# Part of the gathered rows made by one-hot products on TensorE in layers 2 and 3 of a graph network

**Profile.** One profiled execution on the slowest core, in us unless ns is written; L12 is line 12 of the kernel. 1 busy time (PEld: TensorE's weight loads), 2 busy tenths in 40 slices (PEclk: granted clock), 3 DMA queues, 4 the chain that ended last, 5 costly groups with the idle time before them and its releaser, 6 DMA issues. The chain is left out here.

```text
span 4770.4 us, 65864 instructions
## 1 busy us (share of the span) xinstructions
PE 2446.3 (51%) x10228; PEld 1834.5 (38%) x10229; DVE 2215.0 (46%) x8954; ACT 1460.8 (31%) x4384; POOL 3213.6 (67%) x3356
## 2 busy tenths in 40 slices
PE   6444444444267777777734444444454445444443
PEld 6334343434133344343433333333332344444443
DVE  3333333334556666666773222222234445555555
ACT  1344444445066666666620000000013111111111
POOL 4577777775377777777317777777742777777773
PEclk6555555555578888888865555555567555555555
DMA  6333333334223333333212212221121333333332
GB/s 137 101 107 108 108 107 108 107 101 88 64 73 81 82 81 81 82 81 81 35 28 53 53 53 53 53 53 53 53 31 54 83 82 82 82 81 82 82 82 40
DMA packets 170811, 362.98 MB, mean 76 GB/s; under 512 B 61226, under 2 KB 88050, under 8 KB 170110
## 3 DMA queue, kind: packets, MB, share of 16 engines
q0 software_dynamic: 107392, 225.56, 21.3%
q1 hardware_dynamic: 63101, 134.62, 8.8%
HBM read 321.25 MB, written 39.49 MB: 76 GB/s over the span
## 5 line engine op out<-in xcount | busy, mean ns | idle before, releaser
L349 POOL DMA_INDIRECT gath<-table,idx_ring x1536 | 1469.6, 957 | 489.3 <-issue 424.9
L349 POOL DMA_INDIRECT A<-table,idx_ring x1536 | 1475.4, 961 | 468.0 <-issue 429.3
L829 PE MATMUL ps<-weighted,onehot 128*128 128x133 f32 (+2 forms) x4160 | 1156.4, 450 | 352.9 <-DVE onehot L546 181.5
L727 DVE TENSOR_TENSOR A<-A,ps 128x133 f32 (+3 forms) x1664 | 595.2, 358 | 1413.9 <-PE ps L829 796.6
L829 PEld LDWEIGHTS ps<-weighted,onehot 128*128 128x128 f32 x4160 | 896.3, 295 | 537.5 <-issue 354.0
L546 DVE TENSOR_SCALAR onehot<-iota_row,dst_step 128x128 f32<-128x128 f32 x2932 | 653.6, 292 | 82.8 <-issue 74.4
L495 ACT COPY weighted<-weights 128x20 f32<-128x20 f32 (+2 forms) x520 | 108.7, 211 | 1145.0 <-PE ps L829 1133.5
L249 POOL DMA_INDIRECT gath<-table,idx_step x128 | 124.4, 972 | 463.7 <-DMA table<-hs 168.2
L829 PE MATMUL ps<-gath,onehot 128*128 128x128 f32 x832 | 211.7, 436 | 332.6 <-DMA gath<-table,idx_ring 268.5
L829 PE MATMUL ps<-A,onehot 128*128 128x128 f32 x832 | 212.9, 438 | 314.2 <-DMA A<-table,idx_ring 290.6
L485 ACT COPY idx_ring<-idx_step 128x32 int32 (+1 forms) x104 | 22.6, 218 | 1056.8 <-DMA A<-table,idx_ring 485.3
(11 more groups left out here) (379 smaller groups left out, 3092.0 us busy)
## 6 DMA issues: line engine op xcount, KB each, us to landing
A<-hot_rows SPq DMA_DIRECT2D x52, 512.0 KB, 3.6
dst_hi<-hot_rows SPq DMA_DIRECT2D x52, 512.0 KB
gath<-table,idx_ring POOLq DMA_INDIRECT x1536
A<-table,idx_ring POOLq DMA_INDIRECT x1536
A<-dst_rows SPq DMA_DIRECT2D x26, 512.0 KB, 5.7
dst_hi<-dst_rows SPq DMA_DIRECT2D x26, 512.0 KB
hot_rows<-A SPq DMA_DIRECT2D x26, 512.0 KB
hot_rows<-dst_hi SPq DMA_DIRECT2D x26, 512.0 KB, 3.0
```

What stands on the lines that cost most here:

```text
L349: pool.indirect_dma_start(ring[q][:, s, 0:width], None, table, bass.IndirectOffsetOnAxis(ap=idx_ring[:, q, s:s + 1], axis=0)).then_inc(row ...
L727: dve.tensor_tensor(a, a, ps[:, (h % DEPTH) * GPH + g, 0:W], ALU.add).then_inc(flushed, 1)
L829: mm = pe.matmul(ps[:, (h % DEPTH) * GPH + j // GROUP, 0:W], hots[s], rhs, start=(j % GROUP == 0), stop=(j % GROUP == GROUP - 1))
```

**Starting point.**

| what | value |
|---|---|
| time, median of 3 runs (range) | 4774.34 us (4774.2 to 4784.92) |
| the profiled execution's own time | 4772.16 us |
| its span | 4770.4 us |
| mean granted TensorE clock | 0.608 |
| TensorE matmul busy | 2446.3 us (51%) |
| TensorE weight load busy | 1834.5 us (38%) |
| VectorE busy | 2215.0 us (46%) |
| ScalarE busy | 1460.8 us (31%) |
| GpSimd busy | 3213.6 us (67%) |
| indirect gathers in the bodies' loops | 3072 |

**Computes.**

```python
edge_index = jnp.stack([src, dst])
h = relu(layernorm(x)); x = x + L0(h, ...)   # softmax over edges, 1 head
h = relu(layernorm(x)); x = x + L1(h, ...)   # GAT, 3 heads, edge features
h = relu(layernorm(x)); x = x + L2(h, ...)
h = relu(layernorm(x)); x = x + L3(h, ...)
...
# L2: the sum over the edges, before eight weight matrices
agg = segment_sum(h[src] * norm, dst, num_segments=N)
# L3: 8 heads of 16 features, softmax weights shifted by one global maximum
s = leaky_relu(scores_src[src] + scores_tgt[tgt], 0.2)
e = exp(s - max(s))
att = e / (segment_sum(e, tgt, N)[tgt] + 1e-16)
out = segment_sum(p[src] * att[:, :, None], tgt, num_segments=N)
```

**Change tried.** In each looped body of layers 2 and 3, the first steps of hand 0 (three in layer 2, two in layer 3) of the body after next are no longer gathered by GpSimd. They are made on the core. The table stays in SBUF as three bfloat16 parts (`triple`). For such a step VectorE compares the sources with the numbers of all 25 blocks of nodes (one instruction of 128x3200 elements), TensorE multiplies the 25 one-hot blocks with the table's blocks (25 bfloat16 matmuls of 384 or 408 columns into one bank), and VectorE adds the three parts into the ring. The sources come as float rows from DRAM, spread to all partitions (`src_rows`, written once in the prologue). Layer 3's table moves from `tab` to `tab3`. A new `rest` and the parts are made at the start of each of the two loops, and `turn_top3` writes to another bank. The core of the diff:

```diff
+PICKS = {0: 0, 1: 0, 2: 3, 3: 2}
...
+        tab3 = A3[:, STEPS * KW - NB * RW:].rearrange("p (b w) -> p b w", w=RW)
...
+            PN = PICKS[L]
+            PICK_HANDS = HANDS // PN // 2 * 2 if PN else 0
+            if PN:
+                rest = hs[:] if L == 2 else tab3 if L == 3 else tab[:, :, 0:width]
...
+                pick_hots = [pick_home[:, j * NP // 2:(j + 1) * NP // 2].bitcast(BF16).rearrange("p (b e) -> p b e", e=P) for j in range(2)]
+                pick_banks = (4, 5) if L == 2 else (4, 4)
+            def landed(i, q, h):
+                made = PN if h == 0 else 0
+                return (i - q) * (8 * (HAND - made)) + 16 * HAND
...
-                            for j in range(HAND):
+                            for j in range(PN if h == 0 else 0, HAND):
                                 s = h * HAND + j
                                 pool.indirect_dma_start(ring[q][:, s, 0:width], None, table,
...
+                    def load_src(i, q):
+                        first = i * BODY
+                        rows = src_rows[first:first + PN, :] if isinstance(first, int) else src_rows[bass.ds(first, PN), :]
+                        sp.dma_start(pick_src[q], rows.rearrange("s e -> (s e)").unsqueeze(0).broadcast_to([P, PN * P])).then_inc(src_in[q], 16)
...
+                    if PN and L:
+                        for j in range(3):
+                            if j:
+                                act.wait_ge(part_left, j)
+                            act.copy(triple[:, :, j, :], rest).then_inc(part_cut, 1)
...
+                    if PN and L:
+                        for j in range(2):
+                            dve.wait_ge(part_cut, j + 1)
+                            dve.tensor_tensor(rest, rest, triple[:, :, j, :], ALU.subtract).then_inc(part_left, 1)
+                    def pick_hots_of(i, q, k):
+                        if k == 0:
+                            dve.wait_ge(src_in[q], (i + 2 - q) * 8)
+                        dve.wait_ge(picked, i * PN + (k - 1 + 2))
+                        row = pick_src[q][:, k * P:(k + 1) * P].unsqueeze(1).broadcast_to([P, NB, P])
+                        dve.tensor_tensor(pick_hots[(q * PN + k) % 2], row, node_no[:].unsqueeze(2).broadcast_to([P, NB, P]), ALU.is_equal).then_inc(pick_hot, 1)
+                    def keep_pick(i, q, k):
+                        dve.wait_ge(picked, i * PN + (k + 1 + 2))
+                        if L == 2:
+                            dve.wait_ge(flushed, i * (HANDS * GPH) + GPH + 2 * HANDS * GPH)
+                        else:
+                            dve.wait_ge(rows_used, i * HANDS + 1 + 2 * HANDS)
+                        got = ps[:, pick_banks[(q * PN + k) % 2], 0:3 * width].rearrange("p (j w) -> p w j", j=3)
+                        dve.tensor_reduce(ring[q][:, k, 0:width], got, AX.X, ALU.add).then_inc(pick_kept, 1)
...
                     def body(i, q, last):                       # VectorE
                         for h in range(HANDS):
+                            if PN and not isinstance(i, int) and h % PICK_HANDS == 0 and h // PICK_HANDS < PN:
+                                pick_hots_of(i, q, h // PICK_HANDS)
...
+                            if PN and not isinstance(i, int) and h >= 3 and (h - 3) % PICK_HANDS == 0 and (h - 3) // PICK_HANDS < PN:
+                                keep_pick(i, q, (h - 3) // PICK_HANDS)
...
+                    def pick(i, q, h):                          # TensorE, behind the hand h of body i
+                        k, piece = divmod(h - 1, PICK_HANDS)
+                        if k >= PN or piece >= 2:
+                            return
+                        if piece == 0:
+                            if k == 0:
+                                pe.wait_ge(part_cut, cuts)
+                            pe.wait_ge(pick_hot, i * PN + (k + 1))
+                            pe.wait_ge(pick_kept, i * PN + (k + 1 + 2 * PN - len(set(pick_banks))))
+                        for b in range(13 * piece, min(13 * piece + 13, NB)):
+                            mm = pe.matmul(ps[:, pick_banks[(q * PN + k) % 2], 0:3 * width], pick_hots[(q * PN + k) % 2][:, b, :],
+                                           triple[:, b, :, :].rearrange("p j w -> p (j w)"), start=(b == 0), stop=(b == NB - 1))
+                        if piece:
+                            mm.then_inc(picked, 1)
...
+                sp.dma_start(src_rows.rearrange("(c s) e -> s c e", c=NCH), src_f[0:CH, :, :]).then_inc(src_rows_out, 16)
...
                 dve.wait_ge(rows_kept, 4)
+                dve.wait_ge(src_rows_out, 16)
                 dve.tensor_tensor(keep_rows[0:CH, :, 0], eq_f[0:CH, :, 0], same_block[0:CH, :], ALU.mult)
```

More of the change, by code:

```diff
@@ L94, in build_gnn @@
         dst_rows = dram("dst_rows", (STEPS, P), BF16)
+        src_rows = dram("src_rows", (STEPS, P))
         hot_rows = dram("hot_rows", (STEPS // (BODY // 2) * P, BODY // 2 * P), BF16)
@@ L116, in build_gnn @@
         minus_p = sb("minus_p", [P, 1])
+        node_no = sb("node_no", [P, NB])
         ident = sb("ident", [P, P])
@@ L303, in row_pass @@
             acc = A1[:, 0:NB * W].rearrange("p (b w) -> p b w", w=W)
+            PN = PICKS[L]
+            PICK_HANDS = HANDS // PN // 2 * 2 if PN else 0
+            if PN:
+                src_in = [sem(f"L{L}_src_in{q}") for q in range(2)]
+                part_cut, part_left = sem(f"L{L}_part_cut"), sem(f"L{L}_part_left")
+                pick_hot, picked, pick_kept = sem(f"L{L}_pick_hot"), sem(f"L{L}_picked"), sem(f"L{L}_pick_kept")
+                rest = hs[:] if L == 2 else tab3 if L == 3 else tab[:, :, 0:width]
+                chunks = ((0, 15), (15, NB)) if L == 0 else ((0, NB),)
+                cuts = 3 * len(chunks)
+                triple = A1[:, 3400:3400 + -(-NB * width * 3 // 2)].bitcast(BF16)[:, 0:NB * width * 3].rearrange("p (b j w) -> p b j w", j=3, w=width)
+                pick_src = [scan_tmp[:, q * PN * P:(q + 1) * PN * P] for q in range(2)]
+                pick_home = {0: hs[:].rearrange("p b f -> p (b f)"), 2: A3[:, 3328:3328 + NP], 3: A3[:, 0:NP]}[L]
+                pick_hots = [pick_home[:, j * NP // 2:(j + 1) * NP // 2].bitcast(BF16).rearrange("p (b e) -> p b e", e=P) for j in range(2)]
[3 more added lines that the diff above has]
+                return (i - q) * (8 * (HAND - made)) + 16 * HAND
             LEAD = 2 if L == 1 else 1
@@ L358, in _ @@
                 def _(sp):
-                    if L == 2:
+                    def load_src(i, q):
+                        first = i * BODY
+                        rows = src_rows[first:first + PN, :] if isinstance(first, int) else src_rows[bass.ds(first, PN), :]
+                        sp.dma_start(pick_src[q], rows.rearrange("s e -> (s e)").unsqueeze(0).broadcast_to([P, PN * P])).then_inc(src_in[q], 16)
+                    if PN:
+                        for q in range(2):
+                            load_src(2 + q, q)
+                    if L == 2:
+                        if PN:
+                            with sp.Fori(0, BODIES // 2 - 2) as u:
+                                for q in range(2):
+                                    sp.wait_ge(pick_hot, (u * 2 + q + 1) * PN)
+                                    load_src(u * 2 + q + 4, q)
+                            for q in range(2):
+                                sp.wait_ge(src_in[q], 16 * (BODIES // 2 - 1))
                         return
@@ L394, in _, with serve @@
                             sp.dma_start(borders[:, q, :, :].rearrange("s a e -> s (a e)"), runs[q * BODY:(q + 1) * BODY, :]).then_inc(borders_in[q], 16)
-                    with sp.Fori(0, BODIES // 2 - 1) as u:
-                        for q in range(2):
[L397 to L402, removed]
+                    def serve(i, q, more):
+                        if L < 2:
+                            sp.wait_ge(given, i * TURNS + 4)
+                            load(i + 2, q)
+                        if L == 0:
+                            store_hots(i)
+                        reload_dst(i + 1 if L == 3 else i)
+                        if PN and more:
+                            sp.wait_ge(pick_hot, (i + 1) * PN)
+                            load_src(i + 4, q)
+                    if L == 3:
+                        reload_dst(0)
+                    with sp.Fori(0, BODIES // 2 - 2) as u:
+                        for q in range(2):
+                            serve(u * 2 + q, q, True)
+                    for q in range(2):
+                        serve(BODIES - 4 + q, q, False)
                     if L == 0:
                         store_hots(BODIES - 2)
-                    reload_dst(BODIES - 2)
+                    if L < 3:
+                        reload_dst(BODIES - 2)
                     if L == 0:
@@ L473, in body @@
                             for h in range(HANDS):
-                                act.wait_ge(rows_of[q][h], (i + 2 - q) * (8 * HAND))
```

(43 more changed lines are left out.)

**Predicted.** GpSimd's gathers were taken to pace the loops of layers 2 and 3. The sum was 4774 - 90 - 60 + 15 + 3, about 4642 us, range 4618 to 4715.

**Effect.** New time over old: 1.0421, so slower.

The kernel became slower: 4981.24 us (median of 4 runs, 4975.61 to 4985.9) against 4779.53 us (4 runs, 4774.2 to 4784.92), a ratio of 1.0421 with a 95% interval of 1.0402 to 1.0441. The profiled execution took 4980.67 us, its span is 4978.9 us.

What follows compares the result with a forecast made beforehand.

Steps and rivals of the forecast that it cites:

- GpSimd paces both loops: Layers 2 and 3: TensorE waits for GpSimd's gathers, 1.25 us each; 72 and 48 fewer save 90 and 60 us.
- the two corrections in the sum: Added to the time after the savings: 15 us for layer 3's score chain, 3 us for the prologue's source rows.
- VectorE's comparison "fits": Layers 2 and 3: comparison about 3.8 us plus reduction 0.6 us per step; some 13 us on 11, and 9 on 20.
- the shortened bodies: Loop bodies of layers 2 and 3 with fewer gathers, put at 36.2 and 37.5 us; savings hold if nothing else reaches them.
- TensorE fits if the clock rises: Layer 2: 75 pick matmuls fit beside eight hands at 0.26 us each, or 0.37 us at the upper clock; rise expected.
- Layer 3's chain through the scores: Layer 3: comparisons and 50 pick matmuls eat TensorE's 12.9 us slack per body, giving back about 15 us.
- the splitting of the table: Making the table's parts was claimed to lie under the first gathers; no cost was added for it.
- The prologue's wait for the source rows: In the prologue, waiting for the source rows may cost 3 us.
- The strongest way to slower: Clock stays 0.50, picks cost 0.35 us, bodies grow to 43 and 42 us: about 4894 us; slower given 0.08.

**Why the prediction was wrong.**

The forecast was 4642 us, and the kernel took 4981 us. The main cause is shown: VectorE's comparison of 128x3200 elements reads both operands from SBUF, and GpSimd, whose gathers pace the loops of layers 2 and 3, stands still in the middle of a gather until it ends. A gather of 0.94 us becomes one of 3.1 to 4.2 us, 120 times; that is 200.2 us in layer 2 and 132.8 us in layer 3, 333 us, against the 90 + 60 = 150 us that 120 gathers fewer save. With the second operand read from PSUM in layer 2 alone, the same instruction of 3.48 us left the gathers at 0.94 us there, layer 3's stayed stretched, and the kernel took 4766 us. The comparisons, added to the kernel before without any pick matmul, cost 363 us. The Trainium skill, "SBUF — State Buffer", section "Who interferes with whom", says that a VectorE instruction with two SBUF inputs contends with a GpSimd instruction that reads SBUF. The traces agree, for a gather whose indices lie in SBUF: 2.8 us lost per comparison with two inputs in SBUF, under 0.01 us with one. That it is the reading of the indices that stands still is not shown.

Point by point:

- GpSimd paces both loops, and a step not gathered is worth 1.25 us: right. With the comparison cut to 128 elements, all else of the change left in, the kernel took 4644 us; the prediction was 4642 us. That the two lie so close is partly luck: of the two corrections in the sum, 15 us came out by another cause and 3 us not at all (below).
- VectorE's comparison "fits", at an estimated 3.8 us, because VectorE has idle time: this is the step that failed. The length was about right (3.49 us), and in layer 2 VectorE did have the time: with one operand in PSUM and the comparison at full length, that layer's gathers span 961.4 us, and with the comparison cut to 128 elements 961.8 us. But the step priced the instruction by its own engine's spare time and put what it takes from the engine that sets the pace at nothing; that was 2.8 us per comparison, 333 us in all. The saving of 150 us had been given on the condition that nothing else reaches the shortened bodies, and this did.
- TensorE fits if the clock rises: right. Its mean granted clock was 0.76 and 0.72 in windows of layers 2 and 3 where it had been 0.50, with TensorE busy 66% and 62% in place of 41% and 52%. A pick matmul of 384 columns took 0.23 us (409.7 us for 1800), under the 0.26 us that the prediction allowed at 1.2 GHz. The Trainium skill, "TensorE: Matmul & The Clock Gate", section "Step-by-step: what each phase is for", gives by one column per cycle 0.16 us at 2.4 GHz and 0.32 us at 1.2 GHz, as estimates; the measured figure lies between, as the mean clock does.
- Layer 3's chain through the scores eats slack and gives back about 15 us: its size came out by luck (13.5 us with the short comparison), its cause did not. TensorE's wait for the scores did fall, from 334.8 to 175.4 us in the change and to 199.3 us with the short comparison, but there GpSimd did not wait for that chain: between two gathers it idled 0.31 us, as before. The 13.5 us are longer gathers again; some 6 us of them are two beside the splitting of the table, which the prediction put at nothing, held to 3.66 and 3.99 us in that run by subtractions of 3.70 us that read two operands from SBUF.
- The prologue's wait for the source rows, 3 us: not there. Layer 1's first gather, which comes behind the prologue and layer 0, began at 1254.8 us before and at 1252.8 us after.
- The strongest way to slower named TensorE at the lower clock, with 4894 us. That did not happen: the clock rose, and the loss came from GpSimd.

The trace of the kernel before had the warning. The row that priced the comparison, a VectorE sum of two SBUF operands of 3x1024 elements from 2492.35 to 2493.56 us, has these gathers beside it:

```profile
2491.47 0.97 POOL L249 DMA_INDIRECT gath<-table,idx_step  x1 [0.30 <-issue]
2492.75 1.72 POOL L249 DMA_INDIRECT gath<-table,idx_step  x1 [0.30 <-issue]
2494.77 1.70 POOL L249 DMA_INDIRECT gath<-table,idx_step  x1 [0.30 <-issue]
```

The gather begun inside it ends 0.91 us after it, at 1.72 us in place of 0.94; the next long one stands beside two instructions of another kind that also read two operands from SBUF. Read together with the forecast's own price, these rows give, as an estimate, at least some 2.5 us of GpSimd's time for a comparison (3.8 us less the at most 1.25 us until the next gather begins), twice the 1.25 us it was to save.

**What to carry to other kernels.**

When work moves from the engine that sets the pace to another one, ask of each new instruction not only whether its engine has time, but whether it stops the first engine while it runs: look in the trace for the pacing engine's longest instructions and what stood beside them. Where VectorE works beside GpSimd's gathers, a long instruction with two operands in SBUF cost the gathers most of its own length (2.8 of 3.5 us); reading one operand from PSUM took that cost away here, and cutting the instruction into short ones back to back did not reliably do so. The operand was moved in layer 2 alone. What the kernel would take with it moved in layer 3 too was not run; the 4766 us measured, less the 133 us that layer 3's comparisons still cost there, give an estimate of some 4633 us.

**What the runs showed of the hardware.**

- A held gather ends 0.81 to 0.83 us after the comparison, in all 120 cases, while a whole one takes 0.94 us. Gathers begun before the comparison were not held by it, down to one begun 0.02 us ahead of it, nor was one begun 0.002 us after its start; all that began 0.04 us or more after its start, while it ran, were held (the changed kernel and the one with the comparisons added alone).
- 25 instructions of 128x128 elements back to back held a gather to their end or beyond in 75 of 120 cases, and held none in 45. The trains that held a gather took 5.12 to 5.14 us, the others 5.17 to 5.33 us, so VectorE took longer where GpSimd got in. What decides between the two is open.
- In layer 2 the granted clock was 0.50 before, TensorE's lower level of 1.2 GHz, and 0.50 with the comparisons alone. With the pick matmuls added and no gather held by comparisons, its mean over a stretch of 100 us was 0.85 to 0.91, between that level and the upper one of 2.4 GHz.
